# Two pairs of maxima instead of four ahead of the first scores, with K slots on two queues and the mask's work shared anew

**Profile.** One profiled execution on the slowest core, in us unless ns is written; L12 is line 12 of the kernel. 1 busy time (PEld: TensorE's weight loads), 2 busy tenths in 40 slices (PEclk: granted clock), 3 DMA queues, 4 the chain that ended last, 5 costly groups with the idle time before them and its releaser, 6 DMA issues.

```text
span 368.5 us, 6389 instructions; the slowest of 8 cores (361.2 to 368.5 us)
## 1 busy us (share of the span) xinstructions
PE 337.2 (92%) x2362; PEld 207.1 (56%) x2362; DVE 213.2 (58%) x579; ACT 176.9 (48%) x358; POOL 104.8 (28%) x152
## 2 busy tenths in 40 slices
PE   7889998899889998999988999999789988899885
PEld 3335534336534447989843666666479954455363
DVE  4975654783488734545547466644531239896543
ACT  3125774672458854434354433444163524566351
POOL 3300392050211100981111564454146011000000
PEclk9977999999999999999998999999999999899999
DMA  7699972006780170000390000000330000000000
GB/s 161 164 169 369 257 274 69 4 15 153 160 346 2 30 167 6 1 2 0 107 349 2 2 0 2 0 2 0 103 108 0 3 0 3 0 2 3 0 2 15
DMA packets 10692, 28.09 MB, mean 76 GB/s; under 512 B 1627, under 2 KB 5284, under 8 KB 10276
## 3 DMA queue, kind: packets, MB, share of 16 engines
q1 hardware_dynamic: 10228, 26.83, 24.9%
q10 hardware_dynamic: 432, 0.85, 1.0%
HBM read 26.18 MB, written 1.44 MB: 75 GB/s over the span
## 4 chain that ended last, share of the span: by engine, by line
PE 65%; DVE 10%; issue 8%; ACT 7%; DMA 4%; POOL 3%; SPq 0%; POOLq 0%; DVEq 0%; ACTq 0%
PE ps L857 10%; PE ps L1242 8%; PE ps L872 7%; PE ps L433 5%; PE ps L1274 4%; PE ps L451 4%; PE ps L432 4%; PE ps L416 3%; PE ps L1220 2%; PE ps L1110 2%; DVE junk L619 2%; DVE sc L629 2%; DMA ks<-k_slots 2%; PE ps L114 2%; ACT pbuf L576 2%
## 5 line engine op out<-in xcount | busy, mean ns | idle before, releaser
L619 DVE CUSTOM_DVE_ANT_0 junk<-ps,masks 128x512 bf16<-128x512 f32 x64 | 41.2, 687 | 13.2 <-PE ps L416 12.9
L857 PE MATMUL ps<-xn,weights_a 128*128 128x256 f32 x192 | 44.5, 381 | 1.3 <-ACT xn L199 1.0
L576 ACT ACTIVATE pbuf<-ps 128x512 f32<-128x512 f32 x64 | 35.8, 595 | 19.9 <-PE ps L433 19.5
L433 PE MATMUL ps<-qs,ks 98*128 98x256 bf16 (+1 forms) x192 | 38.0, 287 | 1.1 <-ACT qs L559 0.5
L857 PEld LDWEIGHTS ps<-xn,weights_a 128*128 128x128 f32 x192 | 35.2, 190 | 5.9 <-ACT xn L199 1.2
L1320 ACT ACTIVATE pbuf<-ps 128x512 f32<-128x512 f32 x32 | 19.1, 597 | 36.3 <-PE ps L1242 36.3
L114 PE MATMUL ps<-identb 128*128 128x512 bf16 (+1 forms) x123 | 33.2, 390 | 2.5 <-DVE ps L1903 2.5
L1242 PE MATMUL ps<-weights_b,ks 128*128 128x256 f32 (+1 forms) x128 | 31.3, 388 | 0.0
L1345 POOL TENSOR_TENSOR sc<-pbuf 128x512 f32<-128x512 f32 x15 | 19.0, 1267 | 39.4 <-ACT pbuf L1320 39.2
L451 PE MATMUL ps<-pbuf,vs 128*9 128x256 f32 x384 | 28.2, 384 | 1.9 <-ACT pbuf L576 1.3
L1357 DVE TENSOR_REDUCE mx<-ps 128x1 f32<-128x512 f32 x32 | 20.6, 685 | 14.3 <-PE ps L1220 14.0
(11 more groups left out here) (250 smaller groups left out, 607.1 us busy)
## 6 DMA issues: line engine op xcount, KB each, us to landing
weights_a<-in_ffn_w SPq DMA_DIRECT2D x8, 512.0 KB, 12.0
weights_a<-in_ffn_w SPq DMA_DIRECT2D x2, 2048.0 KB, 12.2
ks<-k_slots SPq DMA_DIRECT2D x9, 384.0 KB, 6.7
wide<-in_wide_w SPq DMA_DIRECT2D x1, 2048.0 KB, 24.1
weights_b<-in_ffn_w SPq DMA_DIRECT2D x4, 512.0 KB, 24.7
weights_a<-in_ffn_w1a SPq DMA_DIRECT2D x4, 512.0 KB, 8.7
weights_a<-in_ffn_w1b SPq DMA_DIRECT2D x4, 512.0 KB, 9.8
k_slots<-kparts SPq DMA_DIRECT2D x9, 128.0 KB, 2.2
```

The source lines that it names most:

```text
L433: ins = pe.matmul(o, c.ks[0:R, h, kc * P:kc * P + P], c.qs[0:R, n, :], start=not extra, stop=True)
L576: act.activation(c.pT[g % 2][:, n % GROUP, 2 * hf:2 * hf + 2, :], scores, ACT.Exp).then_inc(s["exped"].sem, 1)
L619: dve.tensor_tensor_reduce(c.junk[:, k, :], c.ps[2 * (u % 2) + k][:, :], other[q], 1.0, -3.4e38, ALU.add, ALU.max, c.mx[:, q, n:n + 1]).th ...
L857: ins = pe.matmul(c.ps[i % 4][:, g * S:g * S + S], w[:, e, f * P:f * P + P], c.xnT[:, :], start=True, stop=True)
```

**Timings so far.**

| what | value |
|---|---|
| time, median of 3 | 369.09 us (367.78 to 370.41) |
| the profiled execution | 370.21 us, span of its slowest core (core 5) 368.5 us |
| spans of the cores | 361.2 us (3 and 6) to 368.5 us (5) |
| mean granted clock | 1.000 on core 3, 0.998 on core 6, 0.977 on core 5 |
| busy, core 5 | PE 92%, DVE 58%, ACT 48%, POOL 28% |
| first score product (L432) on the chain | 22.66 us on core 5, 22.51 on core 6 |
| the last value products (L451 x32) on the chain | from 55.89 us on core 5, from 51.31 on core 6 |
| K's slot reads issued (timeline, core 5) | from 14.92 us |
| starts of two maxima of one unit (timeline, core 5) | 12.94 and 13.55 us |
| an exponential (L576) on the chain | 0.63 us |

**Computes.**

```python
def _L0_xattn_ref(q, k, v, mask, Wq, bq, Wk, bk, Wv, bv, Wo, bo):
    query = _split_heads(q @ Wq + bq)
    key_ = _split_heads(k @ Wk + bk)
    value = _split_heads(v @ Wv + bv)
    scores = jnp.einsum('bhqd,bhkd->bhqk', query, key_) * scale
    scores = jnp.where(mask == 0, NEG_INF, scores)
    attn = jax.nn.softmax(scores, axis=-1)
    ctx = jnp.einsum('bhqk,bhkd->bhqd', attn, value)
    ctx = ctx.transpose(0, 2, 1, 3).reshape(B, S, H * Dk)
    return ctx @ Wo + bo

x = x + _L0_xattn_ref(_layernorm(x, axis=-1), ctx_1024, ctx_1024, mask_Bx1xSxS2_ik1, ...)
x = x + _L0_ffn_ref(_layernorm(x, axis=-1), ...)
...
```

**Patch.** The first attention takes `lead=2` like the others, so that units 0 to 3 of maxima precede the first scores, and units 4 to 15 come in the loop. Its blocks from the fifth on are shared out anew: VectorE adds the mask in blocks 1 and 3 of each four, and in 1, 2 and 3 in the last two pairs (16 blocks; before it was 1, 2 and 3 in the last four pairs, 12 blocks). GpSimd makes the mask's columns, behind the first pair's maxima. K's first read from DRAM goes out on two queues, parts 0 and 2 on SyncE's and part 1 on ScalarE's. SyncE waits for x to land before the constants, the rest of the weights and the mask's columns are issued, and ScalarE waits for the context before the mask's rows. V's projection waits for Q's copies and has another bank of PSUM, and the fillers (`keep_warm`) use bank 4 in the first attention.

```diff
     def load(self, eng, heads, signal, blocks=range(PARTS)):
...
-        self.load(sp, slice(0, 1), s["ks_in"])
+        self.load(sp, slice(0, 1), s["ks_in"], range(PARTS) if self.layer > 0 else (0, 2))
...
+    def scalar_in(self, act):
+
+        act.wait_ge(*self.s["kd_out"].at(16 * PARTS))
+        act.wait_ge(*self.core.kd_zeros.at(16))
+        self.load(act, slice(0, 1), self.s["ks_in"], (1,))
...
-        return self.biased and (i % 2 != 0 or i % 8 == 6) or self.masked and i >= 4 * self.lead and i % 4 != 0
+        return self.biased and (i % 2 != 0 or i % 8 == 6) or self.masked and i > 3 and i % 4 in ((1, 2, 3) if i >= 4 * (HP - 2) else (1, 3))
...
         for b in range(HP):
+            if b == 1 and self.masked:
+                self.mask_columns(pool)
             pool.wait_ge(*s["maxed"].at(4 * b + 4))
...
+        idle = c.ps[6]
         if project_values is not None:
+            pe.wait_ge(*s["q_p0"].at(2))
             project_values(pe)
+            idle = c.ps[4]
...
         if self.masked:
-            self.mask_columns(dve)
             values_in(dve)
...
-        kv0 = NarrowKV(c, 0, (c.ps[7], c.ps[5]), None)
-        at0 = NarrowAttention(c, 0, n0, kv0, lead=4)
+        kv0 = NarrowKV(c, 0, (c.ps[7], c.ps[6]), None)
+        at0 = NarrowAttention(c, 0, n0, kv0)
...
-        at0.bank_waits, at0.late_waits = [kv0.s["ch"].at(1)], [kv0.s["v_cp"].at(1)]
+        at0.bank_waits, at0.late_waits = [kv0.s["ch"].at(1)], []
...
                 load(c.xs[:, :, :], "x", m["x_in"])
                 sp.dma_start(c.attn_w[0][:, 0:2, :], dram["attn_w0"][:, 0:2, :]).then_inc(c.attn_w_in[0].sem, 16)
+                sp.wait_ge(*m["x_in"].at(16))
...
                 load(c.cols[:, :], "cols", c.cols_in)
+                act.wait_ge(*c.ctx_in.at(16))
                 load(c.mraw, "mask_rows", m["mask_in"])
...
                 at0.project_scalar(act)
+                kv0.scalar_in(act)
```

More of the change, by code:

```diff
@@ L299, in sync_rest, with load @@
         self.load(sp, slice(1, GROUP), self.s["ks_rest"])
-    def load(self, sp, heads, signal):
+    def scalar_in(self, act):
+        act.wait_ge(*self.s["kd_out"].at(16 * PARTS))
+        act.wait_ge(*self.core.kd_zeros.at(16))
+        self.load(act, slice(0, 1), self.s["ks_in"], (1,))
+    def load(self, eng, heads, signal, blocks=range(PARTS)):
         c = self.core
         to, of = (w.rearrange("r (g i) t -> r g i t", i=GROUP) for w in (c.ks[:, :, :], c.kd))
-        for block in range(PARTS):
-            sp.dma_start(to[block * PART_ROWS:block * PART_ROWS + PART_ROWS, :, heads, :], of[:, :, heads, :]).then_inc(signal.sem, 16)
+        for block in blocks:
+            eng.dma_start(to[block * PART_ROWS:block * PART_ROWS + PART_ROWS, :, heads, :], of[:, :, heads, :]).then_inc(signal.sem, 16)
 class NarrowAttention(Stage):
@@ L498, in tensor @@
         pe.wait_ge(*s["q_p0"].at(2))
-        keep_warm(c, pe, c.ps[6], 2)
+        keep_warm(c, pe, idle, 2)
         self.leading(pe, 2)
-        keep_warm(c, pe, c.ps[6], 3)
+        keep_warm(c, pe, idle, 3)
         self.shifts(pe, 0)
@@ L667, in mask_rows, with mask_columns @@
         dve.tensor_scalar(c.mrow[:, q, :], c.mraw[:, q, :], 0.0, -BIG, ALU.is_equal, ALU.mult).then_inc(c.mrow_done.sem, 1)
-    def mask_columns(self, dve):
+    def mask_columns(self, pool):
         c = self.core
-        dve.wait_ge(*c.mcol_in.at(16))
+        pool.wait_ge(*c.mcol_in.at(16))
         for half in range(2):
             kc = slice(2 * half, 2 * half + 2)
-            dve.tensor_scalar(c.mcol[:, kc, :], c.mcolraw[:, kc, :], 0.0, -BIG, ALU.is_equal, ALU.mult).then_inc(c.mcol_done.sem, 1)
+            pool.tensor_scalar(c.mcol[:, kc, :], c.mcolraw[:, kc, :], 0.0, -BIG, ALU.is_equal, ALU.mult).then_inc(c.mcol_done.sem, 1)
     def vector_out(self, dve):
```

**Forecast.** The prediction took the slowest core's first attention, about 10 to 58 us, with TensorE's wait for K, as where the change acts. Gains of 1 and 1.6 us there gave 369.1 - 2.6 = 366.5 us, range 361.5 to 372.0.

**Outcome.** Run time went up by 2.0%.

The changed kernel takes 375.81 us (median of 4 runs, 375.43 to 376.97) against 368.43 us for the kernel before on the same chip. The ratio is 1.0197, with a 95% interval of 1.0148 to 1.0246: slower, by 1.5 to 2.5%. The forecast was 366.5 us, in a range of 361.5 to 372.0.

A forecast was written before the change was run, and what follows sets the result against it.

The forecast's parts named there:

- the clock would fall on every core: Start of the first attention's loop: TensorE idle some 5 us before the scores, so half clock expected on every core.
- the half clock would cost near 3 us: First attention's loop: a loss near 3 us, VectorE hiding some of it, where core 5 lost 4.6 us before.
- the slowest core would gain: First attention on the slowest core: gains of 1 and 1.6 us, 369.1 to 366.5 us for the kernel.
- the first scores would start 1.8 us earlier: Wait for K before the first scores: start at about 20.8 us instead of 22.6.
- x ahead: Kernel start: x and attention weights no longer share their first microseconds with mask and constants, put at 1 us.
- the second queue: K's reads before the first scores: one of three leaves the SyncE queue, saving 0.6 us of issue.
- the mask's columns on GpSimd would stay off the path: Before the first scores: the mask halves go to GpSimd, off the path; no time was put on them.
- VectorE's rounds would cost 0.4 to 0.9 us on an undisturbed core: First attention's loop: more maxima and adds, about 4.0 us a round, 29.2 us from first scores against 28.8.
- The forecast's own way to a slower kernel: First attention: half clock 10 us on all cores, nothing hidden, 372 us; slower by over 1% had chance 0.13.

**Why the prediction was wrong.**

The main cause of the 2% loss is the smaller number of maxima made ahead of the first scores, two pairs of heads instead of four. It left TensorE with nothing to do for 4 to 9 us while K came back from DRAM, and the scores started at half clock on all eight cores. By the same step the last maxima end later, and so does GpSimd's work behind them. The kernel before with that one step (two pairs ahead and the new sharing of the mask's adds) took 375.0 us, 1.0188 of the kernel before, as slow as the whole change at 375.8 us and 1.0197. The changed kernel with four pairs ahead again took 370.9 us, 1.0034, which can't be told from no change. The lead and the sharing went together in both runs and were not tried apart, but with TensorE kept busy through the wait their cost in the loop was 0.8 us together. What had kept TensorE busy was filler more than maxima: 12 filler products stood ahead of the four units that moved.

In the profiled runs the spans of the eight cores grew by 7.5 us in the mean (363.9 to 371.4). The first scores started at the same time (22.5 us in both), the stretch from the first score product to the last value product grew by 4.1 us (31.7 to 35.8), that from there to the next norm's power by 1.7, and the rest of the kernel by 1.7. So the loop has a little over half of the loss, and GpSimd's late work, of which the forecast had nothing, most of the rest.

- **That the clock would fall on every core: right.** On the slowest cores TensorE was idle from about 16 to 24 us, and the granted clock then read 0.50. Some 5 us of idle were forecast, and it was 3.6 to 9.2 us. The Trainium skill, "TensorE: Matmul & The Clock Gate", Part 1, says that the clock gate is set by how busy TensorE has been recently, and its section on HAM oscillation tells of a wait for DMA between groups of products after which the next group starts cold; the traces of this case agree, with 0.50 of the clock behind the wait for K's reads.
- **That the half clock would cost near 3 us, core 5's 4.6 us less what VectorE's longer rounds hide: the step that failed, with the one on GpSimd below.** From the first score product to the last value product the changed kernel took 37.1 to 37.4 us on five of eight cores. With 30 filler products in the wait it took 31.5 us on all, and the kernel 372.1 us, 1.0118 of the kernel before. The half clock thus cost 5.8 us on those five, twice the term, and about 2 us on the three where it ended early. What was off was how long the half clock lasts. On core 5 before it was about 10 us (0.50 from 23 to 28 us, 0.52 to 33, 1.00 after that), and the forecast had no more than that; on the five cores it was about 16 us, on the other three 4 to 5. In 16 us at half clock TensorE does the work of 8 at full clock, so with nothing hidden the loss would have been 8 us: by this estimate some 2 us were hidden, about what had been put. More could not be, because TensorE at half clock was the longer of the two: on one such core, from 28 to 38 us, it was busy 5.00 of 5 us at 0.50 of the clock, and VectorE 3.2 to 3.9.
- **That the slowest core would gain since it was throttled already: wrong.** Before, core 5 lost 4.3 us in this loop (35.1 against 30.8), cores 0 and 1 lost 1.4, and the others nothing, so the new loss of 5.8 us was larger than the one it replaced, where 3 against 4.6 had been put. And a loss on most cores gives the slowest of eight no way out: they now span 367.6 to 373.9 us, where six had 361.2 to 364.4.
- **That the first scores would start 1.8 us earlier (1 us by x ahead, 0.6 by the second queue): wrong in both terms.** The terms put for it, 0.6 and 1 us, add up to 1.6 and not 1.8. The first scores started at 20.5 to 24.9 us, in the middle of the cores 0.1 us later than before (22.6 against 22.5). The 1 us for x ahead did not come: VectorE began the statistics of x half a microsecond earlier in the middle of the cores (4.2 against 4.7 us), but ScalarE began K's first part no earlier (8.0 against 7.8 us). In the trace its load of a function table (1.28 us) now stands behind the wait for the context, and the turning of the weights behind that; that this is the reason isn't shown, as without the two waits the first part began at 8.0 us too. The constants held back by x then stood in front of K's parts on the same queue, and K's reads were issued as late as 18.3 us (13.7 to 15.2 before). Without the two waits they went out at 14.5 to 15.1 us, but the 0.6 us for the second queue was at most 0.2 (7.65 instead of 7.85 us from issue to the first score, with 1 to 2 us between cores). That kernel took 375.1 us: these terms gave no gain, and were not the loss. On cores 3, 4 and 6 of the kernel before, the first scores followed the leading products at once, so that there an earlier K alone would have given nothing.
- **That the mask's columns on GpSimd would stay off the path: right on seven cores.** On core 5 of the changed kernel they ended at 21.1 us, and the first score product, at 21.36, waited for them and not for K.
- **That VectorE's rounds would cost 0.4 to 0.9 us on an undisturbed core: right in size.** It was 0.8 us, with rounds of 3.7 us where 4.0 was put.
- **Left out: GpSimd behind the last maxima, the second step that failed.** It starts three memsets of 3.5 us for a later stage, and behind them one of 1.8, only when the last maxima are split. With two pairs ahead they start at 48 to 54 us instead of 39 to 44, so they end after the sum that the next norm is taken of, and the norm's power, also on GpSimd, starts 2.8 us behind the last add instead of 1.0. That is 1.7 us on every core. From the norm's power to the end the changed kernel also took 1.7 us longer (307.0 against 305.3 us, mean of the cores), and 305.1 with the memsets moved between the splits of the maxima. The same split runs through all eight kernels that were profiled. In the four where the memsets end late, TensorE's granted clock read below 1.00 from 61 to 70 us on 22 of 32 cores, and the rest took 306.5 to 307.3 us in the mean; in the four where they don't, it read 1.00 on all 32, and the rest took 305.1 to 305.3 us. So the late memsets cost some 3.4 us in all. With them moved the kernel took 372.9 us, 1.0141 (1.0073 to 1.0208), and with the fillers added to that 370.6 us, 1.0066 (1.0023 to 1.0108).

The forecast's own way to a slower kernel, the half clock for 10 us on all cores with nothing hidden, at 372 us, was near to what happened, but the half clock lasted about 16 us on five cores and 4 to 5 on three, and VectorE hid some of it. It had no term for GpSimd's 1.7 us and the lowered clock behind it, and it was given too small a chance.

**What to carry to other kernels.**

Work done ahead while TensorE waits for a transfer may cost nothing and keep its clock as well (here it was fillers as much as maxima, and fillers alone held the clock at 1.00); before moving it into the loop, count how long TensorE will then stand idle, on every core, and price the start of the loop at half clock, above all where one core at full clock does not help and the slowest sets the time. An engine's last job in a stage also releases what stands behind it in its program: when the maxima move later, look at what GpSimd does next and who waits for that. A transfer made earlier on one queue can make others later, as here the write of K and its reads, so follow the last of them, and not the first.

**What the runs showed of the hardware.**

- Half clock ended at two very different times with the same program. In the changed kernel core 2 was back at 1.00 by 28 us, with first scores at 23.02 us, while core 1, with first scores at 23.75, still showed 0.50 in 33 to 38 us, busy 5.00 of 5 us in that stretch and in the one before. The loop took 33.3 us on one and 37.2 on the other. The kernel before with two pairs ahead alone showed the same two groups, four cores each. What decides between them stays open.
- A memset on GpSimd of 4096 columns took 3.51 us on 64 partitions, and 3.50 on a single one. The Trainium skill, "GPSIMD Engine Reference", Architecture, says that each of its eight cores owns 16 partitions for ordinary compute; a time that does not depend on the number of partitions agrees with that.
- The two halves of the mask's columns took 0.76 us on VectorE and 3.94 us on GpSimd. On VectorE they held no core's first scores; on GpSimd they ended at 21.2 us on core 6, ahead of the first scores at 24.88, but on core 5 the first scores waited for them.
